# Second layer of a fused attention kernel: statistics, rows and banks in another order, a second buffer for centred tokens, and low weight parts on VectorE

**Profiler page.** How to read it: one execution, slowest core, us unless ns; L and a number is a source line. 1 busy time by engine, 2 the same in 40 slices (tenths; PEclk the granted TensorE clock), 3 DMA queues, 4 the chain that set the end, 5 groups by cost and what they waited for, 6 DMA issues and landing times.

```text
span 366.8 us, 5198 instructions; the slowest of 8 cores (365.3 to 366.8 us)
## 1 busy us (share of the span) xinstructions
PE 345.6 (94%) x1766; PEld 235.4 (64%) x1766; DVE 269.1 (73%) x403; ACT 173.4 (47%) x418; POOL 179.4 (49%) x299
## 2 busy tenths in 40 slices
PE   0898999999999999999999999999989999999985
PEld 0875665755455555555444467688877778878774
DVE  2598847678888877788887359599993365489776
ACT  1191656554786668766766834323522421223300
POOL 0123133557776667676444588759530500148430
PEclk9999999999999999999999999999999999999999
DMA  7933400000006100000830001500030000000023
GB/s 186 299 145 103 130 2 1 0 3 0 0 2 156 76 0 1 3 0 0 207 81 3 1 1 44 187 0 2 0 114 2 2 1 0 2 0 0 2 86 143
DMA packets 5209, 18.18 MB, mean 50 GB/s; under 512 B 960, under 2 KB 1472, under 8 KB 4288
## 3 DMA queue, kind: packets, MB, share of 16 engines
q1 hardware_dynamic: 5184, 17.86, 15.9%
HBM read 15.76 MB, written 2.10 MB: 49 GB/s over the span
## 4 chain that ended last, share of the span: by engine, by line
PE 63%; DVE 17%; issue 7%; ACT 6%; POOL 4%; DMA 3%; SPq 0%; DVEq 0%; POOLq 0%; ACTq 0%
PE fill L405 13%; PE scores L457 12%; PE pv_ps L405 12%; PE scores L405 8%; PE pv_ps L470 8%; PE fill L470 6%; DMA x_in<-in_x 3%; DVE neg_max L940 3%; POOL total L1460 2%; DVE ke L1117 2%; ACT xn L775 2%; ACT probs L790 2%; DVE centred_t L1085 1%; PE pv_ps L595 1%; DVE wq L1197 1%
## 5 line engine op out<-in xcount | busy, mean ns | idle before, releaser
L790 ACT ACTIVATE probs<-scores,neg_max 128x512 f32<-128x512 f32 x128 | 86.3, 686 | 54.1 <-DVE neg_max L940 54.0
L940 DVE TENSOR_REDUCE neg_max<-scores 128x2 f32<-128x1024 f32 x64 | 76.4, 1217 | 24.8 <-PE scores L457 24.8
L457 PE MATMUL scores<-qq,kk 64*128 64x512 f32 x384 | 54.0, 410 | 1.7 <-ACT probs L790 1.7
L457 PEld LDWEIGHTS scores<-qq,kk 64*128 64x128 f32 x384 | 33.5, 184 | 27.1 <-issue 13.0
L1365 POOL TENSOR_TENSOR max_shift<-joint_max,neg_max 128x4 f32<-128x4 f32 x32 | 10.8, 338 | 43.1 <-DVE joint_max L947 43.1
L405 PE MATMUL pv_ps<-xn,wqk 128*128 128x512 f32 x120 | 29.9, 397 | 1.7 <-DVE xn L1023 1.7
L470 PE MATMUL pv_ps<-probs,vs 128*64 128x512 f32 x128 | 30.1, 601 | 0.8 <-POOL vs L1391 0.7
L470 PE MATMUL fill<-probs,vs 128*64 128x512 f32 x128 | 29.8, 600 | 0.0
L405 PEld LDWEIGHTS pv_ps<-xn,wqk 128*128 128x128 f32 x120 | 22.0, 188 | 8.7 <-issue 4.3
L790 ACT ACTIVATION_READ_ACCUMULATOR probs<-scores,neg_max 128x1 f32 x128 | 25.8, 202 | 0.0
L1391 POOL TENSOR_TENSOR vs<-v_sb,factor 128x128 f32<-128x128 f32 x64 | 24.2, 400 | 2.5
(11 more groups left out here) (197 smaller groups left out, 666.3 us busy)
## 6 DMA issues: line engine op xcount, KB each, us to landing
x_in<-in_x SPq DMA_DIRECT2D x4, 512.0 KB, 8.4
raw_qk<-in_w_qk SPq DMA_DIRECT2D x4, 512.0 KB, 14.2
wkv_raw<-in_w_kv SPq DMA_DIRECT2D x1, 2048.0 KB, 10.3
x_res<-in_x SPq DMA_DIRECT2D x4, 512.0 KB, 8.2
out<-tok SPq DMA_DIRECT2D x7, 256.0 KB, 2.0
raw_v<-in_w_v SPq DMA_DIRECT2D x1, 1024.0 KB, 13.6
raw_p<-in_w_proj SPq DMA_DIRECT2D x1, 1024.0 KB, 6.3
nf_q<-in_qidx SPq DMA_DIRECT2D x1, 1024.0 KB, 9.2
```

What stands on the lines that cost most here:

```text
L457: mm = pe.matmul(s_ps[half][:, cols(h)], kk[rows, pair % 2, a, s * P:(s + 1) * P], qq[rows, pair % 2, m, cols(half)], start=(n == 0), stop ...
L790: nc.scalar.activation(probs[at][:, h, cols(half)], s_ps[half][:, cols(h)], ACT.Exp, bias=neg_max[:, at, half, h:h + 1], accum_out=row_sum ...
L940: nc.vector.tensor_reduce(neg_max[:, k % DEEP, half, :], s_ps[half][:, :].rearrange("p (h n) -> p h n", h=2), AX_X, ALU.max, negate=True). ...
```

**Starting point.**

- median of 3 runs: 368.9 us (368.4 to 383.63)
- profiled execution, its own time: 368.62 us
- its span on the slowest core: 366.8 us
- spans of the eight cores: 365.3 to 366.8 us
- busy: TensorE matmul: 345.6 us (94%)
- busy: VectorE: 269.1 us (73%)
- busy: ScalarE: 173.4 us (47%)
- busy: GpSimd: 179.4 us (49%)
- granted TensorE clock, core means: 0.993 to 0.999 of full speed

**Computes.**

```python
# layer 0: group norm, 8-head softmax attention over L = 1024 positions, C = 512 channels
h = w_proj @ attention(group_norm(x)) + b_proj
x = x + h
# layer 1: t is x as tokens (1024 x 512)
def _ln_t(v, eps=1e-5):
    m = jnp.mean(v, axis=-1, keepdims=True)
    s = jnp.var(v, axis=-1, keepdims=True)
    return (v - m) / jnp.sqrt(s + eps)
qkv = _ln_t(t) @ W_qkv.T + b_qkv            # linear attention
k = softmax(k, over the tokens)
context = einsum('bhtd,bhdv' over tokens)(k, v)
t = t + (q @ context) @ W_out.T + b_out
t = t + (_ln_t(t) @ w_lora.T) @ W.T         # w_lora from NF4 indices and scales
```

**Modification.** In the K stage the order of means and variances changes: GpSimd sums the tokens of both halves before the squares of the first; TensorE takes the mean of half 1 after the first K tile, the variance of half 0 after the second, and that of half 1 inside the fourth instead of the fifth. Centred tokens have two buffers, so a job waits for the squares of the job before last. The low parts of the k and v weights are made by VectorE right behind the attention loop instead of by GpSimd. The centring of the query weights moves on VectorE from after value tile 1 to around value tile 6. In the Y stage a bank is free once its tile is scaled into SBUF, not once it is added to the tokens; the copy of row block 2 goes between the squares of job 3; the last variance and row block stand earlier, and VectorE's small steps with them.

```diff
--- before.py
+++ after.py
@@ -189,7 +189,7 @@
         wv = place("wv", 64, [P, 2, CH, C], F32R)
         nf4_early = place("nf4_early", 32, [P, 2, C])
         nf4_w = place("nf4_w", 72, [P, CH, C])
-        centred_t = place("centred_t", 64, [P, CH, HALF])
+        centred_t = [place("centred_t", 64, [P, CH, HALF]), place("centred_t1", 208, [P, CH, HALF])]
         wo_raw = place("wo_raw", 72, [P, CH, C])
 
         wp = place("wp", 80, [P, 2, CH, C], F32R)
@@ -477,7 +477,7 @@
                 if n >= 4:
 
                     kind, j = MAIN[n - 4]
-                    pe.wait_ge(left[kind], j + 1)
+                    pe.wait_ge(scaled_ready if kind == "Y" else left[kind], j + 1)
                 return main_ps[MAIN_BANK[t]]
 
             def projection(j, chunks):
@@ -670,14 +670,14 @@
                     mean(0)
             for n in range(SC):
                 tokens_product("K", n, FIRST)
-                if n == 0:
-                    variance(0)
-                elif n == 1:
-                    mean(1)
-                elif n == 4:
+                if n == 3:
                     variance(1)
                 tokens_product("K", n, SECOND)
-                if n == 4:
+                if n == 0:
+                    mean(1)
+                elif n == 1:
+                    variance(0)
+                elif n == 4:
                     rstd_to_rows(0)
                 elif n == 7:
                     rstd_to_rows(1)
@@ -712,18 +712,18 @@
                     mean(2)
                 attention_out(j, SECOND)
             for j in range(7):
-                ffn_out(j, FIRST)
-                if j == 6:
-                    rstd_to_rows(3)
-                ffn_out(j, SECOND)
+                ffn_out(j, early)
+                if j == 4:
+                    variance(3)
+                ffn_out(j, [CH - 1])
                 if j == 0:
                     variance(2)
                 elif j == 1:
                     mean(3)
                 elif j == 2:
                     rstd_to_rows(2)
-                elif j == 4:
-                    variance(3)
+                elif j == 5:
+                    rstd_to_rows(3)
             ffn_out(7, WHOLE)
 
         @block.scalar
@@ -826,10 +826,11 @@
                 act.wait_ge(left["H"], j + 1)
                 nc.scalar.activation(t_split[:, HI, o, cols(half)], tok[:, o, cols(half)], ACT.Copy).then_inc(t_hi, 1)
 
-            def square(job):
-                for c in range(CH):
+            def square(job, chunks=WHOLE):
+                for c in chunks:
                     act.wait_ge(centred, CH * job + c + 1)
-                    nc.scalar.activation(centred_t[:, c, :], centred_t[:, c, :], ACT.Square).then_inc(squared, 1)
+                    part = centred_t[job % 2][:, c, :]
+                    nc.scalar.activation(part, part, ACT.Square).then_inc(squared, 1)
 
             def copy_rows(job):
                 act.wait_ge(rows_ready, job + 1)
@@ -895,8 +896,9 @@
             square(2)
             for j in range(5, 8):
                 token2_hi(j)
-            square(3)
+            square(3, FIRST)
             copy_rows(2)
+            square(3, SECOND)
             copy_rows(3)
 
         @block.vector
@@ -1052,6 +1054,10 @@
                 if k in (0, 2, 4):
                     split_qk_weights(k // 2 + 1)
             reciprocal_sum(UNITS - 1)
+            for c in range(CH):
+                dve.wait_ge(wkv_hi, c + 1)
+                nc.vector.tensor_tensor(wkv[:, LO, c, :], wkv_raw[:, c, :], wkv[:, HI, c, :].bitcast(F32), ALU.subtract)\
+                    .then_inc(wkv_split, 1)
             for half in range(2):
 
                 dve.wait_ge(a_hi, 2 * (PAIRS - 1) + half + 1)
@@ -1078,11 +1084,11 @@
 
             def centre(job):
                 dve.wait_ge(mean_ready, job + 1)
-                if job > 0:
-
-                    dve.wait_ge(sq_total_ready, job)
+                if job > 1:
+
+                    dve.wait_ge(sq_total_ready, job - 1)
                 for c in range(CH):
-                    nc.vector.tensor_tensor(centred_t[:, c, :], tok[:, c, cols(job % 2)], rows_ps, ALU.subtract)\
+                    nc.vector.tensor_tensor(centred_t[job % 2][:, c, :], tok[:, c, cols(job % 2)], rows_ps, ALU.subtract)\
                         .then_inc(centred, 1)
 
             def add_eps(job):
@@ -1162,8 +1168,8 @@
             token(7)
             token_lo(6)
             token_lo(7)
+            centre(1)
             add_eps(0)
-            centre(1)
             keys(0)
             keys(1)
             rstd_diagonal(0)
@@ -1189,12 +1195,6 @@
             identity_times(k_max[:, :], 2).then_inc(k_diag_ready, 1)
             vals(0)
             vals(1)
-
-            dve.wait_ge(wq_summed, CH)
-            nc.vector.tensor_scalar(wq_mean[:, :], wq_sum[:, :], 1.0 / C, None, ALU.mult).then_inc(wq_averaged, 1)
-            dve.wait_ge(wq_averaged, 1)
-            for c in range(CH):
-                nc.vector.tensor_scalar(wq[:, c, :], wq[:, c, :], wq_mean[:, c:c + 1], None, ALU.subtract).then_inc(wq_centred, 1)
             vals(2)
             shift_keys(0)
             shift_keys(1)
@@ -1207,7 +1207,13 @@
             vals(5)
             shift_keys(6)
             shift_keys(7)
+
+            dve.wait_ge(wq_summed, CH)
+            nc.vector.tensor_scalar(wq_mean[:, :], wq_sum[:, :], 1.0 / C, None, ALU.mult).then_inc(wq_averaged, 1)
             vals(6)
+            dve.wait_ge(wq_averaged, 1)
+            for c in range(CH):
+                nc.vector.tensor_scalar(wq[:, c, :], wq[:, c, :], wq_mean[:, c:c + 1], None, ALU.subtract).then_inc(wq_centred, 1)
             vals(7)
 
             dve.wait_ge(ctx_made, SC)
@@ -1308,10 +1314,11 @@
             centre(3)
             result(0)
             result(1)
+            result(2)
             add_eps(3)
-            result(2)
+            result(3)
             rstd_diagonal(3)
-            for j in range(3, 8):
+            for j in range(4, 8):
                 result(j)
 
         @block.gpsimd
@@ -1353,11 +1360,6 @@
                 table = nf4_early[:, c, :] if c < 2 else nf4_w[:, c, :]
                 dst = table if j == 0 else nf4_upper[c % 2] if j == 1 else nf4_line[:, NF4_SLOT[j], :]
                 nc.gpsimd.tensor_scalar(dst, nf4_q[:, c, :], -float(first), slope, ALU.add, ALU.mult).then_inc(nf4_lined, 1)
-
-            def w_lo(c):
-                pool.wait_ge(wkv_hi, c + 1)
-                nc.gpsimd.tensor_tensor(wkv[:, LO, c, :], wkv_raw[:, c, :], wkv[:, HI, c, :].bitcast(F32), ALU.subtract)\
-                    .then_inc(wkv_split, 1)
 
             def shifts(k):
                 pool.wait_ge(max_joined, k + 1)
@@ -1433,8 +1435,6 @@
                     attention_lo(k // SC - 1, k % SC // 2 - 1)
             joined_sums(UNITS - 1)
             scaled_values(UNITS - 1)
-            for c in range(CH - 1):
-                w_lo(c)
 
 
             def add_chunk(job, squares, c):
@@ -1456,7 +1456,7 @@
                 if c > 1:
                     pool.wait_ge(pool_sum[half], before + c - 1)
                 done = pool_sum[half] if c < CH - 1 else (sq_total_ready if squares else total_ready)
-                part = [centred_t[:, i, :] if squares else tok[:, i, cols(half)] for i in (0, c)]
+                part = [centred_t[half][:, i, :] if squares else tok[:, i, cols(half)] for i in (0, c)]
                 nc.gpsimd.tensor_tensor(buffer[:, :], part[0] if c == 1 else buffer[:, :], part[1], ALU.add).then_inc(done, 1)
 
             def reciprocal_deviation(job):
@@ -1467,17 +1467,12 @@
                 for c in range(1, CH):
                     add_chunk(job, squares, c)
 
-            def norm_statistics(first):
-
-                sums(first, True)
-                sums(first + 1, False)
-                reciprocal_deviation(first)
-                sums(first + 1, True)
-                reciprocal_deviation(first + 1)
-
             sums(0, False)
-            w_lo(CH - 1)
-            norm_statistics(0)
+            sums(1, False)
+            sums(0, True)
+            reciprocal_deviation(0)
+            sums(1, True)
+            reciprocal_deviation(1)
 
             pool.wait_ge(left["H"], 8)
             nc.gpsimd.memset(v1[:, :, :, HD:HD + 1], 1.0).then_inc(ones_set, 1)
@@ -1500,7 +1495,11 @@
             weight_lo(wlora, nf4_w, wl_hi, wl_split)
             weight_lo(wo, wo_raw, wo_hi, wo_split)
             sums(2, False)
-            norm_statistics(2)
+            sums(2, True)
+            sums(3, False)
+            reciprocal_deviation(2)
+            sums(3, True)
+            reciprocal_deviation(3)
 
 
 def kernel(**inputs):
```

**Effect.** The kernel needs nearly the same time, 0.23% more.

The changed kernel takes 369.36 us (median of 12 runs) against 368.85 for the kernel before (12 runs, same chip), a ratio of 1.0023 with a 95% interval of 1.0013 to 1.0032. It is a little slower, where 2 us faster was forecast. The medians take in all executions, four slow ones of the 12 before and one of the 12 after, while each ratio here is of the fast executions alone, so that a ratio can differ a little from the quotient of two medians. The profiled execution took 369.95 us.

What follows compares the result with a forecast made beforehand. TensorE was taken to bound the second layer, so little more than its 3.0 us of waits and the tail could be gained. 1.0 - 1.1 + 2.1 = 2.0 us off 368.9 gave 366.9 us, range 365.6 to 368.7.

Steps and rivals of the forecast that it cites:

- net here: 1.1 us lost: Key stage: the 0.9 us mean wait goes, new variance waits of 0.7 and 1.3 us come; 1.1 us lost.
- 0.7 and 1.3 us: Key stage: new TensorE waits for the first variance (0.7 us) and the second, asked for in the fourth tile (1.3).
- the likeliest way to a slower kernel: Key stage: GpSimd's later squares make the two variance waits 5 us together instead of 2.0, time 369.9 us.
- The gain at the context, 1.0 us: Context: moving the query weights' centring behind the key shifts on VectorE removes the whole 1.0 us wait.
- The gain at the end, 2.1 us: Output stage: 1.1 us bank wait goes, VectorE ends about 1.1 us behind TensorE, not 2.1; 2.1 us gained.
- No cost: Before the last attention tile: four low-part operations of k and v weights fit VectorE's idle time, no cost.

**Why the prediction was wrong.**

The prediction was 366.9 us, 2.0 us less than before, as a sum of 1.0 us gained at the context, 1.1 lost in the key stage and 2.1 gained at the end; it measured 369.36 against 368.85, by the ratio 0.23% slower (0.13 to 0.32%), or 0.8 us.

**The main cause: the second variance stands too early, and TensorE's clock falls behind the wait.** The change asks for the variance of the second half in the middle of the fourth key tile, while GpSimd still sums its squares. TensorE waits 1.52 us, runs eight one-column matmuls, and then, on five of eight cores in the profiled execution, its granted clock goes from 1.00 to the lower level for a while: over the 9 us behind the wait it is 0.81 on four cores and 0.62 on the slowest, in windows of 1 us 0.50, and on the slowest core six matmuls took 2.91 us against 1.63 on a core that kept its clock. That adds 1.7 us to the four cores and 3.2 to the slowest. With this one variance put back into the fifth tile and all else kept as changed, the wait and the dips (these falls of the clock) went and the kernel took 365.92 us (ratio 0.9932, interval 0.9915 to 0.9950). With the wait left where it was but filled by six matmuls whose result nobody uses, the dips went as well and it took 367.73 us (0.9982, 0.9971 to 0.9992): more work, less time.

The clock's fall behind idle time is what the Trainium skill describes in "TensorE: Matmul & The Clock Gate", section "HAM oscillation — how this bites in real kernels": waits between bursts of matmuls let the gate fall to half rate, and the next burst starts slow. The trace agrees in kind (0.50 in windows of 1 us behind the wait, matmuls at about half speed), and the filled wait shows that it is the idleness that counts here. The waits of that section's example are longer than the one here, and the measurement decides: in this kernel 1.5 us, with another wait of 0.7 us some 5 us earlier, was enough on five of eight cores. A wait of 0.7 us as the longest of the stage, or one of 0.9 us as in the kernel before, brought no dip on any of eight cores.

**The step that failed: "net here: 1.1 us lost" in the key stage.** Its mechanism was right as far as it went. The waits were forecast as 0.7 and 1.3 us and measured 0.68 and 1.52, plus 0.18 for the mean, where none was forecast; the stage, from the first key tile until TensorE first spreads a reciprocal deviation over rows, lost 1.75 us on a core that kept its clock (19.49 against 17.74 us), not 1.1. 1.5 of it are the waits (2.4 less the 0.9 of before); that the rest is what a stop costs beside its wait is argued, not shown. All of it hangs on the second variance: with that one in the fifth tile the stage took 17.7 to 17.8 us, as before. What failed is the price: a wait was taken at its own length, and the 1.7 to 3.2 us of slower matmuls behind it were in no term. The prediction rightly saw these two waits as the likeliest way to a slower kernel, yet as waits of 5 us together instead of 2.0; that its 369.9 us came near the measured time is luck, since the waits were 2.2 us and the rest was the clock. With the measured terms the sum comes out: 1.0 and 1.85 us gained, 1.75, 0.3 and, on a core with one dip, 1.7 lost make 0.9 us slower, against 0.8 by the ratio.

**The gain at the context, 1.0 us, was right.** The wait for the keys' exponential is gone. With the key stage's order put back and all else as changed, the moved centring too, the wait was gone as well, while the last stage's part alone left it at 1.0 us. But the key stage's new order alone, with the centring where it was, also takes it away, since TensorE then comes 1.75 us later to the context. So the gain and the loss aren't independent: that order alone made the kernel 0.39% slower (370.58 us), while putting it back in the changed kernel took 0.96% off (365.76 us).

**The gain at the end, 2.1 us, was right in kind, and measured 1.85.** With the last stage's part alone the kernel took 366.32 us (0.9948, 0.9933 to 0.9963). The 1.1 us wait for the bank went and VectorE ends 0.9 us behind TensorE instead of 2.1. The term left out that the last variance, asked for earlier, waits 0.5 us for GpSimd.

**"No cost" for the low parts on VectorE was off by 0.3 us.** They do fit into VectorE's idle time, but GpSimd's scaling of the last values, which TensorE waits for, took 2.60 us beside them and 0.76 without. "SBUF — State Buffer" of the Trainium skill, section "SBUF: two separate sides", says that a VectorE operation with two inputs in SBUF and a GpSimd operation that reads SBUF hold one shared port pair in turn, each for a whole instruction. The trace agrees: on the slowest core the first of VectorE's four subtractions (5.02 us together from 207.31) ends near 208.56, and GpSimd's operation on four elements per partition, begun at 207.47, ends at 208.57 after 1.10 us instead of 0.20. With the low parts back on GpSimd the stretch from the attention loop's end to the first key tile was 0.3 us shorter and the kernel took 368.71 us (1.0001, 0.9991 to 1.0012).

What stays open: why with the same waits some cores dip and others not, and one twice as long. The profiled executions show it on four to six of eight cores where the long wait is idle, and on none where it is gone or filled. Whether the shorter wait ahead of it and the eight one-column matmuls behind it have a part in the dip isn't separated: no run has the long wait without them.

**What to carry to other kernels.**

Before a small dependent matmul is moved forward in TensorE's order, count when its input is ready, and leave it behind enough other work: here a variance asked for half a tile before its input was ready cost 1.5 us of waiting and 1.7 to 3.2 us of slower matmuls behind it. If TensorE is busy nearly all the time, price a new wait of it as the wait plus what the granted clock may lose after it, and look at that clock core by core in the window behind the wait, since the slowest core sets the time. A wait removed downstream may go by itself when something upstream gets later, so gains of separate stages don't simply add.

**What was not expected of the hardware.**

- The granted clock fell behind 1.5 us of idle TensorE and eight one-column matmuls, in a stage where it was otherwise mostly busy, and not behind 0.7 us followed by the same eight matmuls. How busy TensorE was from 236 to 243 us doesn't tell the cores apart: core 0 lost its clock after 5.89 of 7.00 us, core 7 kept it after 5.30.
- The same program with the same waits kept its clock on three cores and lost it on five in one execution: 135.8 to 139.1 us for the same stretch.
- A GpSimd operation on 128x4 elements took 1.10 us instead of 0.20 beside VectorE's 128x1024 subtraction of 1.25 us.
